# A two-layer graph network on one core: cells and last layer rewritten, norms and scaled rows made behind the cells

## The chip, the cores and the metric

One Trainium2 chip, one of its cores. The metric is the device time of one execution in microseconds (us). Engines: TensorE (PE; its weight loads are shown as PEld), VectorE (DVE), ScalarE (ACT), GpSimd (POOL) and SyncE (SP, here only an issuer of DMAs).

## What is computed

4096 nodes with 128 features (x) and a dense 4096x4096 adjacency that is almost all zeros. Layer 0 is a gated graph network with two GRU cells, layer 1 a normalized graph convolution; each ends with a sum with its input and a layer norm:

```python
x = _layernorm(x + _L0_gnn_ref(x, adj, adj, ...), axis=-1)
x = _layernorm(x + _L1_gnn_ref(x, adj, L1_gnn_W), axis=-1)
# in layer 0
edge_output = _gru_cell(node_support, h, edge_Wih, edge_Whh, edge_bih, edge_bhh)
node_output = _gru_cell(edge_support, h, node_Wih, node_Whh, node_bih, node_bhh)
return de[:, None] * edge_output + dn[:, None] * node_output
# _gru_cell
r = jax.nn.sigmoid(ir + hr)
z = jax.nn.sigmoid(iz + hz)
n = jnp.tanh(inn + r * hn)
return (1.0 - z) * n + z * hstate
# layer 1
A_hat = adj + jnp.eye(adj.shape[0], dtype=adj.dtype)
d_inv_sqrt = jnp.sum(A_hat, axis=1) ** (-0.5)
A_norm = d_inv_sqrt[:, None] * A_hat * d_inv_sqrt[None, :]
out = A_norm @ (x @ W.T)
return jax.nn.relu(out)
```

## The kernel before

The program has three parts, one after the other: the score phase (neighbour sums and attention scores), the attention phase (edge support) and `update_phase`, line 1247, the only one whose work the change alters. The first two leave the neighbour sums, the edge support and the row sums of the adjacency (`row_parts`) in DRAM.

`update_phase` does two things.

**The cells.** 8 chunks of 512 nodes, features on the partitions. For each chunk SyncE loads `inputs` (three 256 KB tiles: sums, support, x) and `state` (x again). ScalarE rounds the inputs (`high_inputs`), VectorE makes what the rounding left (`low_inputs`), and TensorE multiplies with rounded and low weights, three matmuls for each product, first the edge cell, then the node cell: 18 of 128x512 each (`gate_sum`, `new_sums`). For each cell ScalarE makes the gates (`gate_values`), VectorE the argument of the new state (`gate`), ScalarE its tanh (`new_state`), GpSimd the difference to the old state (`state_change`), VectorE the blend (`blend`). GpSimd adds both cells (`add_cells`), TensorE transposes the sum to rows, two chunks later, into the PSUM bank `turned` (`turn`), which is a gate bank of the node cell, VectorE scales it with the diagonal and adds x (`mix`), and takes statistics (`row_stats`). The orders are written out by hand in each engine's `cells` or `chunk`. TensorE starts when `w_low_ready` is set (line 1821); `w_low` (line 1610) is made after a wait for the load of `x_rows` (line 1608), the 2 MB of x in rows.

**Between.** The last turns and mixes, then the moments of all 32 row tiles (lines 1680 to 1688), variance, row sums (1690 to 1694), roots on ScalarE (1530, 1531), one reciprocal (1696).

**The last layer.** 8 chunks of 512 columns. For each chunk 8 groups: SyncE loads 1 MB of the adjacency (`adj_t`, four slots, line 1420), ScalarE rounds it (`high`, four slots, line 1567), VectorE makes the rest (`low`, four slots, `split_low`, line 1598), TensorE multiplies 4 row tiles with it, three matmuls each (lines 1851 to 1853). Chunk 0 also makes the rows for all chunks, four row tiles ahead of each group: norm (`norm_rows`, line 1705), scaled and rounded on ScalarE (line 1536), the rest on VectorE (`scaled_rest`, line 1712). After 8 groups TensorE adds the chunk's own rows (line 1860), which GpSimd has summed (`own_rows`, line 1470). The end of a chunk is worked off within the next: `gather_end` on ScalarE, `rows_out` on TensorE (line 1837, after group 1), relu on ScalarE (group 4), `second_mix` on VectorE (after group 5: sum, statistics, aggregates, variance), a root on ScalarE (line 1554), `second_norm` on VectorE (after group 7), store by SyncE.

## Time and profile before

| what | us |
|---|---|
| median of 3 runs | 1587.07 (1581.97 to 1587.08) |
| profiled execution, its own time | 1587.7 |
| its span, first to last instruction | 1585.9 |
| first load of `update_phase` issued | 1244.68 |
| first matmul of the cells | 1263.59 |
| last edge blend done, next instruction | 1354.24 |
| first matmul of the last layer | 1368.97 |
| first matmul of its second chunk | 1404.29 |

Times within the profile count from the start of the span. Engine rows name the line of the kernel. A timeline row gives the start, the length and, in brackets, how long the engine had been idle and who released it; for "x4" the length spans four instructions that overlap a little. The PSUM banks `gates` are shown as p_gate, also in the last layer.

### The profile page before, as it was taken

The numbers are of one execution on the slowest core, as the hardware profiler recorded it, in microseconds if no ns is written. First come the engines' busy times: TensorE is split into PE (matmuls) and PEld (weight loads), VectorE is DVE, ScalarE is ACT, GpSimd is POOL, SyncE is SP. The second block draws the span as 40 slices with busy tenths as digits, with TensorE's granted clock in tenths as the row PEclk, the third lists the DMA queues.
The fourth block names the chain that finished last, engine by engine and source line by source line (L and its number), as shares of the span: only waits on it lengthen the run. The fifth ranks groups of instructions, "written<-read, shape, count | busy, mean of one in ns | idle before, by whom it ended". The sixth has DMA issues, their size and how long they took to land. (4 is left out here: it accounts for less than half of the span.)

```text
span 1585.9 us, 19060 instructions
## 1 busy us (share of the span) xinstructions
PE 1369.5 (86%) x6272; PEld 941.7 (59%) x6272; DVE 1341.6 (85%) x1235; ACT 1106.9 (70%) x1058; POOL 599.1 (38%) x468
## 2 busy tenths in 40 slices
PE   6999999359989999899899899898988388489997
PEld 5655555226656666566566566665655266368786
DVE  4888888549999999998999999999998178987886
ACT  5988999177777777777777777777655165666674
POOL 0000000015557557557566566566665033120000
PEclk9999999769999999999999999999999599699999
DMA  7877777454545545455455455453221534389894
GB/s 284 278 274 263 279 271 258 119 230 145 160 146 159 165 148 159 154 160 157 155 158 161 154 159 166 151 162 120 80 87 54 160 98 148 109 298 353 324 379 179
DMA packets 71891, 295.93 MB, mean 187 GB/s; under 512 B 8812, under 2 KB 14444, under 8 KB 53916
## 3 DMA queue, kind: packets, MB, share of 16 engines
q1 hardware_dynamic: 68108, 288.41, 54.1%
q10 hardware_dynamic: 3696, 6.46, 1.1%
q8 instruction: 42, 0.69, 0.2%
q14 instruction: 45, 0.37, 0.1%
HBM read 288.38 MB, written 6.46 MB: 186 GB/s over the span
## 5 line engine op out<-in xcount | busy, mean ns | idle before, releaser
L702 POOL TENSOR_TENSOR p_weighted_low<-p_weighted,p_weighted_high 128x512 fp32r<-128x512 f32 x384 | 497.1, 1310 | 350.0 <-ACT p_weighted_high L807 350.0
L807 ACT CAST p_weighted_high<-p_weighted 128x1536 fp32r<-128x1536 f32 x256 | 378.5, 1479 | 223.3 <-DVE p_weighted L979 216.4
L979 DVE TENSOR_TENSOR p_weighted<-p_ps_look,p_adj_t 128x1536 f32<-128x1536 f32 x256 | 449.5, 1756 | 60.9 <-DVE p_weighted_low L988 38.3
L988 DVE TENSOR_TENSOR p_weighted_low<-p_weighted,p_weighted_high 128x1024 fp32r<-128x1024 f32 (+1 forms) x256 | 355.5, 1389 | 0.4 <-ACT p_weighted_high L807 0.4
L1151 PE MATMUL p_ps_gathered<-p_weighted_high,x_high 128*128 128x512 f32 x768 | 246.1, 422 | 0.1
L1151 PE MATMUL p_ps_gathered<-p_weighted_low,x_high 128*128 128x512 f32 x768 | 228.1, 398 | 2.5 <-POOL p_weighted_low L702 2.0
L1151 PE MATMUL p_ps_gathered<-p_weighted_high,x_low 128*128 128x512 f32 x768 | 229.2, 400 | 0.0
L1140 PE MATMUL p_ps_look<-p_chosen,p_table 32*128 32x512 f32 x768 | 129.3, 497 | 75.6 <-DVE p_weighted L979 74.7
L322 DVE TENSOR_TENSOR p_low<-p_adj_t,p_high 128x2048 fp32r<-128x2048 f32 x64 | 146.3, 2286 | 34.5 <-PE p_ps_masks L405 31.9
L1151 PEld LDWEIGHTS p_ps_gathered<-p_weighted_high,x_high 128*128 128x128 f32 x768 | 135.3, 190 | 62.7 <-issue 35.2
L1151 PEld LDWEIGHTS p_ps_gathered<-p_weighted_low,x_high 128*128 128x128 f32 x768 | 145.7, 190 | 40.4 <-POOL p_weighted_low L702 2.9
L1151 PEld LDWEIGHTS p_ps_gathered<-p_weighted_high,x_low 128*128 128x128 f32 x768 | 146.3, 191 | 34.8
L1598 DVE TENSOR_TENSOR p_low<-p_adj_t,p_high 128x2048 fp32r<-128x2048 f32 x64 | 144.4, 2288 | 25.4 <-ACT p_high L1567 25.4
L1140 PEld LDWEIGHTS p_ps_look<-p_chosen,p_table 32*128 32x128 f32 x768 | 48.4, 182 | 168.3 <-DVE p_weighted L979 156.8
L694 POOL TENSOR_TENSOR p_adj_t<-p_adj_t,p_off_diag 128x128 f32<-128x128 f32 x32 | 22.0, 708 | 333.9 <-DMA p_adj_t<-in_adj_c 333.9
L792 ACT ACTIVATE p_mask<-p_adj_t 128x1024 fp32r<-128x1024 f32 x128 | 134.2, 1055 | 12.3 <-POOL p_adj_t L694 9.6
L1567 ACT CAST p_high<-p_adj_t 128x2048 fp32r<-128x2048 f32 x63 | 119.4, 1910 | 27.6 <-DMA p_adj_t<-in_adj_c 25.2
L213 ACT CAST p_high<-p_adj_t 128x2048 fp32r<-128x2048 f32 x64 | 121.3, 1896 | 22.9 <-DVE p_scores L306 17.3
L797 ACT ACTIVATE p_stage<-p_stage 128x1024 f32<-128x1024 f32 x128 | 135.1, 1056 | 0.0
L214 ACT ACTIVATE p_signs<-p_adj_t 128x2048 bf16<-128x2048 f32 x64 | 121.9, 1905 | 0.0
L1851 PE MATMUL p_gate<-p_high,p_scaled_high 128*128 128x512 f32 x256 | 103.5, 404 | 20.4 <-DVE p_scaled_low L1712 10.8
L395 PE MATMUL p_ps_sums<-p_high,x_high 128*128 128x512 f32 x256 | 108.9, 425 | 12.4 <-DVE p_negative L325 12.4
(147 smaller groups left out, 1825.8 us busy)
## 6 DMA issues: line engine op xcount, KB each, us to landing
p_adj_t<-in_adj_c SPq DMA_DIRECT2D x138, 1024.0 KB, 5.3
p_stage<-in_adj SPq DMA_DIRECT2D x128, 512.0 KB, 3.9
p_adj_t<-in_adj_c SPq DMA_DIRECT2D x108, 512.0 KB, 3.6
p_diag<-in_diag_row ACTq DMA_DIRECT2D x8, 256.0 KB, 4.0
p_x_cols<-in_x_cols SPq DMA_DIRECT2D x1, 2048.0 KB, 8.0
neighbour_sums<-p_sums ACTq DMA_DIRECT2D x8, 256.0 KB, 4.0
edge_support<-p_support_t ACTq DMA_DIRECT2D x8, 256.0 KB, 2.2
p_inputs<-neighbour_sums SPq DMA_DIRECT2D x8, 256.0 KB, 2.9
```

What stands on the lines that cost most here:

```text
L213: nc.scalar.copy(high[:, slot], adj_t[:, slot]).then_inc(high_ready, 1)
L214: nc.scalar.activation(signs[:, slot], adj_t[:, slot], ACT.Sign).then_inc(signs_ready, 1)
L322: nc.vector.tensor_tensor(low[:, g % 2], adj_t[:, slot], high[:, slot].bitcast(F32), ALU.subtract)
L702: nc.gpsimd.tensor_tensor(weighted_low[:, m % LEAD, h], weighted[:, m % LEAD, h], weighted_high[:, m % LEAD, h].bitcast(F32), ALU.subtract) \
L792: nc.scalar.activation(mask[:, i % MASKS], adj_t[:, i % ADJ], ACT.Sign).then_inc(masked, 1)
L797: nc.scalar.activation(stage[:, r % 2], stage[:, r % 2], ACT.Copy, accum_out=row_parts[:, part, t:t + 1]).then_inc(rows_summed, 1)
L807: nc.scalar.copy(weighted_high[:, m % LEAD], weighted[:, m % LEAD]).then_inc(high_ready, 1)
L979: nc.vector.tensor_tensor(weighted[:, m % LEAD], ps_look[:], adj_t[:, i % ADJ, k].unsqueeze(1).broadcast_to([P, HEADS, CHUNK]), ALU.mult). ...
L988: nc.vector.tensor_tensor(weighted_low[:, m % LEAD, heads], weighted[:, m % LEAD, heads], weighted_high[:, m % LEAD, heads].bitcast(F32), ...
L1140: last = nc.tensor.matmul(ps_look[:, h], table[rows, t * P:(t + 1) * P], chosen[rows, c % 2], start=True, stop=True)
L1151: return nc.tensor.matmul(ps_gathered[h][:], x[:, t, :], of[:, slot, h], start=first and t == 0, stop=final and t == LAST)
L1598: nc.vector.tensor_tensor(low[:, slot], adj_t[:, slot], high[:, slot].bitcast(F32), ALU.subtract).then_inc(low_ready, 1)
```

## The change

In `update_phase`:

- The loads of x rows go into `mixed` itself, and `w_low` doesn't wait for them. Biases, identity, diagonal, row sums and w1 are loaded by ScalarE's queue. SyncE issues x rows and six adjacency groups right after the inputs of chunks 0 and 1; the inputs and the state of chunks 2 to 7 follow.
- Aggregates, norm and scaled rows of a chunk are made in the cells' loop, two and three chunks behind the cells. Roots and reciprocals are replaced by the power -0.5 on GpSimd, for the cells, the row sums and the second norm.
- The last three chunks' mixes, norms and scaled rows are interleaved with the first three groups of the last layer.
- `adj_t` has six slots instead of four, `low` two instead of four and no longer shares memory with the cells' tiles.
- Loops over chunks are written out. Semaphores of the attention phase's other branch are shared with those of the branch taken.

```diff
+        ADJ = 6
+        RING = 4
+        LOWS = 2
+        LAST_TURN = GROUPS * CHUNKS
...
-        adj_t = sbuf("p3_adj_t", [P, RING, GROUP, CHUNK])
+        adj_t = sbuf("p3_adj_t", [P, ADJ, GROUP, CHUNK])
+        low = sbuf("p3_low", [P, LOWS, GROUP, CHUNK], F32R)
...
+            def load_adj(n):
+                c, g = divmod(n, GROUPS)
+                wait(sync, low_ready, n - ADJ + 1)
+                sync.dma_start(adj_t[:, n % ADJ], io["adj_c"][c, g]).then_inc(in_adj[n % ADJ], 16)
...
+                sync.dma_start(w[:, c, IN], io[f"{cell}_w_in"]).then_inc(in_w, 16)
+                sync.dma_start(w[:, c, OF_STATE], io[f"{cell}_w_state"]).then_inc(in_w, 16)
+            load_state(0)
+            load_inputs(1)
+            load_state(1)
+            sync.dma_start(mixed[:], io["x"].rearrange("(t p) h -> p t h", p=P)).then_inc(in_x_rows, 16)
+            for n in range(ADJ):
+                load_adj(n)
+            for c in range(2, CHUNKS):
+                load_inputs(c)
+                load_state(c)
+            for n in range(ADJ, LAST_TURN):
+                c, g = divmod(n, GROUPS)
+                load_adj(n)
+                if c >= 2 and g == 4:
+                    store(c - 2)
+            store(CHUNKS - 2)
+            store(CHUNKS - 1)
...
+            def invert_deviation(c):
+                pool.wait_ge(moments_ready, c + 1)
+                at = slice(c * ROWS, (c + 1) * ROWS)
+                nc.gpsimd.tensor_scalar(variance[:, at], moments[:, at, 1], EPS, None, ALU.add) \
+                  .then_inc(variance_ready, 1)
+                pool.wait_ge(variance_ready, c + 1)
+                nc.gpsimd.tensor_tensor(inverse[:, at], variance[:, at], power[:, 0:ROWS], ALU.pow) \
...
+            def invert_second(c):
+                pool.wait_ge(second_moments_ready, c + 1)
+                wait(pool, result_ready, c)
+                nc.gpsimd.tensor_scalar(second_variance[:], second_moments[:, :, 1], EPS, None, ALU.add) \
+                  .then_inc(second_variance_ready, 1)
+                pool.wait_ge(second_variance_ready, c + 1)
+                nc.gpsimd.tensor_tensor(second_inverse[:], second_variance[:], power[:, 0:ROWS], ALU.pow) \
...
+            for c in range(CHUNKS):
+                if c:
+                    state_change(CELLS * c - 1, NODE, 1 - c % 2)
+                    add_cells(c - 1)
+                if c >= 2:
+                    invert_deviation(c - 2)
+                pool.wait_ge(in_state[c % 2], 16 * (c // 2 + 1))
+                state_change(CELLS * c, EDGE, c % 2)
+                if c == 1:
+                    invert_degree()
+            state_change(CELLS * CHUNKS - 1, NODE, 1)
+            add_cells(CHUNKS - 1)
+            invert_deviation(CHUNKS - 2)
+            invert_deviation(CHUNKS - 1)
             own_rows(0)
-            with pool.Fori(1, CHUNKS) as c:
+            for c in range(1, CHUNKS):
                 own_rows(c)
+                invert_second(c - 1)
+            invert_second(CHUNKS - 1)
...
+            def scale_rows(c):
+                act.wait_ge(degree_ready, 1)
+                act.wait_ge(normed, c + 1)
+                for t in rows_of(c):
+                    last = nc.scalar.activation(scaled_high[:, t], mixed[:, t], ACT.Copy, scale=degree[:, t:t + 1])
+                last.then_inc(scaled_high_ready, 1)
+
+            def round_adj(n):
+                act.wait_ge(in_adj[n % ADJ], 16 * (n // ADJ + 1))
+                if n < RING:
+                    act.wait_ge(gates_summed, CELLS * CHUNKS)
+                    act.wait_ge(inputs_low_ready, CHUNKS)
+                else:
+                    act.wait_ge(group_done, n - RING + 1)
+                nc.scalar.copy(high[:, n % RING], adj_t[:, n % ADJ]).then_inc(high_ready, 1)
...
+            act.wait_ge(in_w, 64)
+            nc.scalar.copy(w_high[:], w[:]).then_inc(w_high_ready, 1)
+            act.dma_start(bias_in[:, EDGE], io["edge_bias_in"]).then_inc(in_bias, 16)
+            act.dma_start(bias_state[:, EDGE], io["edge_bias_state"]).then_inc(in_bias, 16)
+            act.dma_start(bias_in[:, NODE], io["node_bias_in"]).then_inc(in_bias, 16)
+            act.dma_start(bias_state[:, NODE], io["node_bias_state"]).then_inc(in_bias, 16)
+            act.dma_start(identity[:], io["identity"]).then_inc(in_rest, 16)
+            act.dma_start(diag[:], io["diag_cols"]).then_inc(in_rest, 16)
+            act.dma_start(row_parts[:], dram["row_parts"]).then_inc(in_rest, 16)
+            act.dma_start(w1[:], io["w1_t"]).then_inc(in_w1, 16)
+            act.wait_ge(bias_ready, 1)
+            for c in range(CHUNKS):
                 n = CELLS * c
+                if c < CHUNKS - 1:
+                    high_inputs(c + 1)
+                if c:
                     new_state(n - 1, NODE)
                 gate_values(n, EDGE)
+                if c >= 3:
+                    scale_rows(c - 3)
                 new_state(n, EDGE)
                 gate_values(n + 1, NODE)
+            round_adj(0)
             new_state(CELLS * CHUNKS - 1, NODE)
+            scale_rows(CHUNKS - 3)
+            round_adj(1)
+            scale_rows(CHUNKS - 2)
+            round_adj(2)
+            scale_rows(CHUNKS - 1)
+            for n in range(3, LAST_TURN):
+                c, g = divmod(n, GROUPS)
+                round_adj(n)
+                if c and g == 1:
+                    gather_end(c - 1)
+                if c and g == 4:
+                    positive(c - 1)
+            gather_end(CHUNKS - 1)
+            positive(CHUNKS - 1)
...
+            def split_low(n):
                 dve.wait_ge(high_ready, n + 1)
+                wait(dve, group_done, n - LOWS + 1)
+                nc.vector.tensor_tensor(low[:, n % LOWS], adj_t[:, n % ADJ], high[:, n % RING].bitcast(F32),
                                         ALU.subtract).then_inc(low_ready, 1)
...
+            low_inputs(0)
+            dve.wait_ge(w_high_ready, 1)
+            nc.vector.tensor_tensor(w_low[:], w[:], w_high[:].bitcast(F32), ALU.subtract) \
+              .then_inc(w_low_ready, 1)
+            dve.wait_ge(in_bias, 64)
+            nc.vector.tensor_tensor(bias_sum[:], bias_in[:], bias_state[:], ALU.add).then_inc(bias_step, 1)
+            nc.vector.tensor_scalar(bias_state_half[:], bias_state[:], 0.5, None, ALU.mult).then_inc(bias_step, 1)
+            dve.wait_ge(bias_step, 2)
+            nc.vector.tensor_scalar(bias_half[:], bias_sum[:], 0.5, None, ALU.mult).then_inc(bias_ready, 1)
+
+            for c in range(CHUNKS):
+                n = CELLS * c
+                if c < CHUNKS - 1:
+                    low_inputs(c + 1)
+                if c == 1:
+                    add_row_parts()
+                    dve.wait_ge(in_x_rows, 16)
+                if c >= 3:
+                    scaled_rest(c - 3)
+                if c >= 2:
+                    mix(c - 2)
+                gate(n, EDGE)
+                if c:
+                    blend(c - 1, n - 1, NODE)
+                if c >= 2:
+                    row_stats(c - 2)
+                gate(n + 1, NODE)
+                if c >= 2:
+                    norm(c - 2)
+                blend(c, n, EDGE)
+            split_low(0)
+            blend(CHUNKS - 1, CELLS * CHUNKS - 1, NODE)
+            mix(CHUNKS - 2)
+            row_stats(CHUNKS - 2)
+            scaled_rest(CHUNKS - 3)
+            norm(CHUNKS - 2)
+            split_low(1)
+            mix(CHUNKS - 1)
+            row_stats(CHUNKS - 1)
+            scaled_rest(CHUNKS - 2)
+            norm(CHUNKS - 1)
+            split_low(2)
+            scaled_rest(CHUNKS - 1)
+            for n in range(3, LAST_TURN):
+                c, g = divmod(n, GROUPS)
+                split_low(n)
+                if c and g == 5:
+                    second_mix(c - 1)
+                if c and g == 7:
+                    second_norm(c - 1)
             second_mix(CHUNKS - 1)
+            second_norm(CHUNKS - 1)
...
+            pe.wait_ge(w_low_ready, 1)
+            for c in range(CHUNKS):
+                if c == 2:
+                    pe.wait_ge(in_rest, 48)
+                chunk(c)
+            pe.wait_ge(act_gates, CELLS * CHUNKS - 1)
+            pe.wait_ge(pre_ready, CELLS * CHUNKS - 1)
+            sum_group(0)
+            pe.wait_ge(act_gates, CELLS * CHUNKS)
+            turn(CHUNKS - 2)
+            sum_group(1)
+            turn(CHUNKS - 1)
             pe.wait_ge(in_w1, 16)
+            for n in range(2, LAST_TURN):
+                c, g = divmod(n, GROUPS)
+                sum_group(n)
+                if c and g == 1:
+                    rows_out(c - 1)
+                if g == GROUPS - 1:
+                    add_own(c)
+            rows_out(CHUNKS - 1)
```

## Rows read from the trace of the kernel before

**Rows 1.** Page, busy time, share of the span and instructions of each engine

```profile
PE 1369.5 (86%) x6272; PEld 941.7 (59%) x6272; DVE 1341.6 (85%) x1235; ACT 1106.9 (70%) x1058; POOL 599.1 (38%) x468
```

**Rows 2.** Timeline, start of the update phase: start, length, engine, line, instruction [idle before]

```profile
1244.68 0.33 SPq L1376 DMA_DIRECT2D p_inputs<-neighbour_sums  x1
...
1252.42 5.46 SPq L1376 DMA_DIRECT2D p_inputs<-neighbour_sums  x1
...
1261.73 1.76 DVE L1610 TENSOR_TENSOR p_w_low<-p_w,p_w_high 128x1536 fp32r<-128x1536 f32 x1 [8.05 <-DMA p_x_rows<-in_x]
...
1263.59 0.76 PE L1785 MATMUL p_gate<-p_inputs_high,p_w_high 128*128 128x512 f32 x1 [22.25 <-DVE p_w_low L1610]
...
1276.01 1.48 ACT L1483 CAST p_inputs_high<-p_inputs 128x1536 fp32r<-128x1536 f32 x1
```

**Rows 3.** Stretches: length, busy time of each engine, granted clock, DMA share, GB/s

```profile
1257.00:1259.00 2.00, 0.00 (x0) 0.00 (x0) 0.00 (x0) 0.00 (x0) 0.00 (x0) 0.50 1.07 292
1342.00:1344.00 2.00, 2.00 (x12) 1.67 (x11) 1.50 (x3) 1.20 (x2) 1.51 (x2) 1.00 1.00 422
1357.00:1366.00 9.00, 1.08 (x4) 0.71 (x4) 8.41 (x51) 0.35 (x2) 0.00 (x0) 0.50 0.34 117
```

**Rows 4.** Timeline of VectorE, one chunk of the cells

```profile
1299.28 1.70 DVE L1629 SCALAR_TENSOR_TENSOR p_cell_out<-p_scaled,p_new 128x512 f32<-128x512 f32 x1
1300.90 1.75 DVE L1589 TENSOR_TENSOR p_inputs_low<-p_inputs,p_inputs_high 128x1536 fp32r<-128x1536 f32 x1
...
1309.62 0.69 DVE L1625 SCALAR_TENSOR_TENSOR p_scaled<-p_update,p_change 128x512 f32<-128x512 f32 x1 [0.47 <-POOL p_change L1441]
...
1311.96 1.75 DVE L1589 TENSOR_TENSOR p_inputs_low<-p_inputs,p_inputs_high 128x1536 fp32r<-128x1536 f32 x1
```

**Rows 5.** Groups by line: count, busy us, mean ns, idle before

```profile
L1712 DVE SCALAR_TENSOR_TENSOR p_scaled_low<-p_mixed,p_inverse,p_scaled_high 128x128 fp32r<-128x128 f32 x32 | 9.1, 344 | 0.0
L1705 DVE TENSOR_SCALAR p_mixed<-p_mixed,p_moments,p_inverse 128x128 f32<-128x128 f32 x32 | 8.8, 341 | 0.0
...
L694 POOL TENSOR_TENSOR p_adj_t<-p_adj_t,p_off_diag 128x128 f32<-128x128 f32 x32 | 22.0, 708 | 333.9 <-DMA p_adj_t<-in_adj_c 333.9
...
L1447 POOL TENSOR_TENSOR p_both<-p_cell_out 128x512 f32<-128x512 f32 x8 | 10.3, 1286 | 41.4 <-DVE p_cell_out L1629 41.4
```

**Rows 6.** Timeline, from the last edge blend to the second chunk

```profile
1354.24 0.68 DVE L1625 SCALAR_TENSOR_TENSOR p_scaled<-p_update,p_change 128x512 f32<-128x512 f32 x1
...
1368.97 0.76 PE L1851 MATMUL p_gate<-p_high,p_scaled_high 128*128 128x512 f32 x1 [10.76 <-DVE p_scaled_low L1712]
...
1374.05 0.39 PE L1851 MATMUL p_gate<-p_high,p_scaled_high 128*128 128x512 f32 x1
...
1395.67 7.65 POOL L1470 TENSOR_TENSOR p_own<-p_scaled_high,p_scaled_low 128x512 f32<-128x512 f32 x1 [38.69 <-DVE p_scaled_low L1712]
...
1404.29 0.57 PE L1851 MATMUL p_gate<-p_high,p_scaled_high 128*128 128x512 f32 x1
```

**Rows 7.** Stretches, chunks 1 to 7 of the last layer, between own rows

```profile
1453.52:1479.57 26.05, 24.21 (x114) 19.64 (x113) 20.54 (x24) 16.90 (x15) 1.42 (x1) 1.00 0.91 329
...
1529.24:1552.81 23.57, 23.57 (x114) 19.80 (x113) 21.31 (x24) 16.96 (x15) 1.92 (x1) 1.00 0.98 368
...
sum 171.44, PE 167.71 PEld 139.15 DVE 143.53 ACT 114.03 POOL 11.89; mean PE 23.96 PEld 19.88 DVE 20.50 ACT 16.29 POOL 1.70
```

**Rows 8.** Waits in chunks 1 to 7: who, for whom, us, times, longest

```profile
ACT p_high L1567 <- DMA p_adj_t<-in_adj_c: 25.2, 32, 2.1
```

**Rows 9.** Timeline, chunk 6 of the last layer

```profile
1528.80 0.48 PE L1851 MATMUL p_gate<-p_high,p_scaled_high 128*128 128x512 f32 x1
...
1534.34 1.05 PE L1837 MATMUL p_gate<-p_w,p_gathered 128*128 128x128 f32 x8
...
1540.81 0.68 DVE L1719 TENSOR_TENSOR p_second<-p_relu,p_mixed 128x512 f32<-128x512 f32 x1
...
1542.54 0.38 DVE L1727 BATCH_NORM_AGGREGATE p_moments<-p_stats 128x2 f32<-128x6 f32 x4
```

458 lines of the change are left out of this document (134 added, 324 removed).

## The prediction

> **What bounds the kernel now.** First the page: TensorE is busy 86% of the span and VectorE 85% [rows 1], which says little, as the stages have different limits. The change touches only the last 341 us, so I read these by timeline. The update phase begins at 1244.68; TensorE starts at 1263.59, once VectorE has made the low weights at 1261.73, and that instruction waited 8.05 us for the 2 MB load of x_rows [rows 2]. The cells run at one chunk per 11.06 us (low inputs at 1300.90, again at 1311.96), paced by VectorE: beside its work there are two idles of just under 0.5 us (the one before the blend is shown) and one instruction of 1.70 us that otherwise takes 0.69 [rows 4]. The first chunk of the last layer lasts from TensorE's start at 1368.97 to 1404.29 [rows 6]; VectorE paces it with norms, scaled rows and low parts in one queue. The other seven chunks take 23.57 us when TensorE paces them, three of them longer (one of 26.05 us is shown), and 171.4 us together [rows 7]. In the slow ones ScalarE waits for the adjacency, 25.2 us in all [rows 8].
>
> I sum against the profiled execution, 1587.7 us (span 1585.9, 1.8 around it); the median of the three runs is 0.6 lower.
>
> **Edits costed at nothing.** Shared semaphores of the attention phase belong to a branch that isn't taken. Loops written out change no work. x read into `mixed` saves memory. The table load for the roots had 9 us of waiting behind it. `row_parts`, `diag` and `identity` come over ScalarE's queue long before their use.
>
> **1. Start of the phase.** The low weights no longer wait for x_rows. The four weight loads are issued about 1 us earlier, so ScalarE's rounding and VectorE's subtraction follow on each other, with the subtraction at about 1253.0 instead of 1261.73. TensorE starts at 1254.9: 8.7 us gained. The biases now come from ScalarE, eight issues of about SyncE's length (0.33 us [rows 2]); they land near 1258.6 and the first gates are wanted at 1261.4, so they are hidden. But SyncE now issues, ahead of the inputs of chunk 2: x (2.1 MB) and six adjacency loads (6.3 MB). No wait holds these back. ScalarE took the inputs of chunk 2 at 1276.01 [rows 2]; 8.7 us earlier is 1267.3, and it waits for them in front of everything else of its chunk, with VectorE's low inputs behind it. When do they land? Small packets, x among them, moved at 292 GB/s, the adjacency at 422 GB/s [rows 3]. 2.9 MB of inputs, states and weights at some 320 GB/s from 1246 on, 9.0 us; x 7.2; the six 15.0; the inputs 2.0; and some 0.8 for the landing: about 1280. So 12.7 us of the stage are a new stall, and ScalarE is 4.0 us later than before. Next, the load of the state of chunk 2 (a wait for two changes) now stands ahead of the inputs of chunk 3 on SyncE; that puts them 10 us after the stall's end where they are wanted after 8. Half of that is made up by VectorE work already done. Start: **+4.5**, between 0 (everything at 422 GB/s) and +9.
>
> A rule on order: the 5.46 us that SyncE spent on the one issue after x_rows [rows 2] shows a full queue, not its order. The Trainium skill (DMA: Bandwidth & Descriptors, Queues, rings and completion order) says that each DMA engine consumes one issuer's descriptors in ring order and takes turns between issuers; by it the inputs can't pass the six loads. If they did, rival C would hold.
>
> **2. Cells.** VectorE gets, per chunk, four norms and four scaled rests, 1.04 us each set as they follow on each other (means 341 and 344 ns, overlapping) [rows 5], and four aggregates, 0.4 [rows 9]: 2.5 us. The idle of 0.46 before the gates goes. The other, before the blend, doesn't: GpSimd now makes two powers' instructions between `both` and `change`. They are not in the trace. The nearest below is GpSimd's 128x128 product, 0.71 on average, above that its 128x512 sum, 1.3 [rows 5]. The line through both meets zero columns at 0.5; I take 0.5 each for 4 columns, with two wakes of 0.1 (VectorE to TensorE, 1263.49 to 1263.59 [rows 2]) 1.2 together; the norm starts 0.5 late for it, and `change` runs into `scaled`, as it now does into `cell_out` (the 1.70). Per chunk 2.5 - 0.4 + 0.5 = 2.6 to 2.7. Five chunks have all of it, the first of six lacks the scaled rest: 5 x 2.7 + 1.6 = **+15**. ScalarE's scaling (1.3 us) fits in its idle time. Bounds: all idle and all port time absorb it, +1 (rival B); powers of 1.3 us each and a scaled rest that waits for ScalarE's late gates, +24.
>
> On the port: rows 6 show `own` held for 7.65 us, exactly until three low parts had ended, where it takes 1.3 otherwise. The Trainium skill (SBUF — State Buffer, Who interferes with whom) calls the pair of ports of VectorE and GpSimd an exclusive lock held for an instruction and adds that `tensor_scalar` can take it as well in a two-port mode. By that, the four norms would block with `change`, 1.1 us more a chunk, and the sum would be 7 higher. No row here shows it; I leave it out.
>
> **3. From the last blend of the edge cell (1354.24, called 0) to TensorE's second chunk.** Before: 1404.29, so 50.05 [rows 6]. After, on paper: low(0) 0 to 2.3; TensorE takes group 0 before turn(6), and it does so at 1.2 GHz after idling, as before (twelve matmuls from 1368.97 to 1374.05 and the last's end: 5.2 us; granted clock 0.50 ahead of it [rows 3]), then the turn: 8.6. Here VectorE, done with the blend at 3.6, is late: mix(6) waits. Mix, statistics, aggregates 2.5, scaled rest 1.0, powers 1.3, norm 1.0: low(1) starts at 14.5. Group 1 waits for it, turn(7) waits for group 1 (22.1 + 1.0), mix(7) for the turn: low(2) starts at 29.0, group 2 at 31.4, at 1.2 GHz again, group 3 at 36.6, then 2.73 a group (1528.80 to 1534.34 for two [rows 9]) and 0.8 for own rows: 51.1. One transfer of work to the cells, but three groups and two turns in line. **+1**, between -4 and +6; bounds from VectorE's work alone (rival B) give -15.
>
> **4. Seven chunks.** `low` has two slots instead of four, so low(n) may start only when group n-2 is done: start of group n-1 plus 0.3. 2.29 and a wake make 2.7 of 2.73: TensorE still paces, with nothing to spare. Then second_mix stands between low(5) and low(6) and takes 2.1 us (from 1540.81 to the aggregates' end at 1542.92 [rows 9]). With group 3's start as 0: low(5) 3.0 to 5.3, mix to 7.3, low(6) to 9.6, group 6 at 9.75 instead of 8.19: 1.55 us lost. low(6) and low(7) run back to back to 11.8 and lock GpSimd's powers out; VectorE waits 1.3 for them, norm 1.0, low(8) at 14.2, its group at 16.6 against 16.1: 0.5 lost. GpSimd's own rows fall into the slack beside rows_out. 23.57 + 2.05 = 25.6 a chunk; seven make 179.5 against 171.4: **+8**. The six adjacency slots are counted in this: no chunk waits for data at 8.4 MB in 25.6 us. Bounds: -6 without any loss (7 x 23.6), +16 if powers take 1.3 us each.
>
> **5. End.** Two GpSimd instructions instead of ScalarE's root and two small ones of VectorE: **+0.7**, 0 to 2.
>
> **Sum.** 4.5 + 15 + 1 + 8 + 0.7 = +29; 1587.7 + 29.2 = 1616.9, less 0.6 for the median: 1616.
>
> **Rivals.**
> A. Powers on GpSimd are dear, 3 us rather than 0.5. Six cell chunks get 2.5 each, the two at the transition too, seven chunks 2.5: about +37, 1653. Against: the operands have 4 columns; for: no row shows the function.
> B. Faster. VectorE's new work takes the place of its waiting instead of adding to it. Place: its queue in the cells, the transition, and the low ring. Price: cells +1 (0.93 idle and 1.0 of port time against 2.5), transition -15 (18 us of VectorE work until low(3) in place of 31), chunks -6. With the start +4.5 and 0.7 that is -15: 1572. It decides from the point where a cell chunk stays under 11.5 us and mix(6) finds its turn done. Against: rows 4 show only 0.93 idle, and TensorE's order puts the turn behind a group. Half of it (cells +1, transition -15, chunks +8) is -1: no change.
> C. The six loads don't hold back the inputs of chunk 2: the start is -8.7, the sum +16, 1603. It would also do if they were quicker.
> D. The change doesn't do what it says: no overlap arises, since group 0 alone runs before the turn. That is in my forecast; it is why the transition gives nothing.
>
> **Chances.** Forecast (1600 to 1635, C at its lower side) 0.63, of it C 0.13; A 0.12; B whole 0.12; B half, or small terms that cancel, 0.13. A measurement of this kernel tells about 0.5% (8 us) from no change. Faster 0.12, same 0.13, slower 0.75. Range: the sum of the lower bounds without B is near 1590 and of the upper near 1640; both ends together are unlikely, but they leave the tails of B and A to the outside: 1588 to 1640.
>
> **What would show it.** TensorE's first matmul of the phase 9 us earlier, and then ScalarE's rounding of chunk 2's inputs after a wait of over 10 us for a DMA; cell chunks of 13.5 to 14; two waits of VectorE for turns (about 5 and 6 us) after the last cells; in each later chunk a TensorE stall of 1.5 us before group 6, and the ScalarE wait for adjacency gone. Wrong if cell chunks stay at 11 to 12, if the inputs come by 1268, or if no stall follows second_mix; a GpSimd power of over 1 us speaks for A.

## The result, and the profile after

The changed kernel takes **1618.5 us** (median of four runs, 1616.2 to 1620.5) against 1587.1: 1.0209 times the time before, 95% interval 1.019 to 1.0227. The forecast was 1616. The sum came out nearly right, but three of its five terms were off, and they offset each other, which is luck. (One run of the kernel before took 7192.85 us and is left out; its cause is not known.)

The page of the changed kernel, engines as in [rows 1]: the busy times move by 12 us at most, except GpSimd's, which grows by 56.

```profile
PE 1381.4 (85%) x6272; PEld 949.3 (59%) x6272; DVE 1342.8 (83%) x1216; ACT 1102.3 (68%) x1047; POOL 655.1 (40%) x503
```

The same instants as in [rows 2], timeline of the start of the phase (which began at 1245.46 here, 0.8 later than before):

```profile
1252.24 10.43 SPq L1395 DMA_DIRECT2D p_adj_t<-in_adj_c  x6
...
1256.16 0.80 PE L1744 MATMUL p_gate<-p_inputs_high,p_w_high 128*128 128x512 f32 x1 [14.04 <-DVE p_w_low L1681]
...
1262.52 0.17 DVE L1684 TENSOR_TENSOR p_bias_sum<-p_bias_in,p_bias_state 128x6 f32<-128x6 f32 x1 [6.42 <-DMA p_bias_state<-in_node_bias_state]
...
1282.48 1.47 ACT L1498 CAST p_inputs_high<-p_inputs 128x1536 fp32r<-128x1536 f32 x1 [12.31 <-DMA p_inputs<-in_x_cols]
...
1292.00 1.48 ACT L1498 CAST p_inputs_high<-p_inputs 128x1536 fp32r<-128x1536 f32 x1 [1.33 <-DMA p_inputs<-in_x_cols]
```

TensorE starts 7.4 us sooner than in [rows 2], 8.2 if both are counted from the start of the phase. Then ScalarE waits 12.31 us for the inputs of chunk 2, so it rounds them 6.5 us later than before (5.7 from the start of the phase).

One cell chunk on VectorE, for comparison with [rows 4], and GpSimd beside it:

```profile
1323.26 1.75 DVE L1590 TENSOR_TENSOR p_inputs_low<-p_inputs,p_inputs_high 128x1536 fp32r<-128x1536 f32 x1
1325.74 1.14 DVE L1652 SCALAR_TENSOR_TENSOR p_scaled_low<-p_mixed,p_degree,p_scaled_high 128x128 fp32r<-128x128 f32 x4 [0.73 <-ACT p_scaled_high L1521]
...
1332.81 0.69 DVE L1603 SCALAR_TENSOR_TENSOR p_gated<-p_reset,p_half_state 128x512 f32<-128x512 f32 x1 [1.05 <-ACT p_update L1507]
1333.54 0.69 DVE L1607 TENSOR_TENSOR p_pre<-p_gate,p_gated 128x512 f32<-128x512 f32 x1
1334.15 2.34 DVE L1645 TENSOR_SCALAR p_mixed<-p_mixed,p_moments,p_inverse 128x128 f32<-128x128 f32 x4
...
1337.13 0.69 DVE L1616 SCALAR_TENSOR_TENSOR p_cell_out<-p_scaled,p_new 128x512 f32<-128x512 f32 x1
1337.74 1.75 DVE L1590 TENSOR_TENSOR p_inputs_low<-p_inputs,p_inputs_high 128x1536 fp32r<-128x1536 f32 x1
```

```profile
1332.21 1.04 POOL L1452 TENSOR_TENSOR p_inverse<-p_variance,p_power 128x4 f32<-128x4 f32 x1
1333.22 1.44 POOL L1430 TENSOR_TENSOR p_change<-p_state,p_new 128x512 f32<-128x512 f32 x1
1335.07 1.34 POOL L1430 TENSOR_TENSOR p_change<-p_state,p_new 128x512 f32<-128x512 f32 x1 [0.41 <-ACT p_new L1514]
```

This chunk lasts 14.48 us where one lasted 11.06; the chunks around it take 14.5 to 14.8. Three things can be seen: two idles of VectorE for ScalarE (0.73 and 1.05), a norm of 2.34 us beside GpSimd's two changes (1.11 where GpSimd is idle), and a `cell_out` back at 0.69 where [rows 4] had 1.70.

Two waits stand outside this chunk: one in chunk 2, behind the power of the degrees on GpSimd, and one in the last chunk (GpSimd, then VectorE):

```profile
1293.51 5.81 POOL L1444 TENSOR_TENSOR p_degree<-p_row_sum,p_power 128x32 f32<-128x32 f32 x1
```

```profile
1300.61 0.69 DVE L1612 SCALAR_TENSOR_TENSOR p_scaled<-p_update,p_change 128x512 f32<-128x512 f32 x1 [2.42 <-POOL p_change L1430]
...
1369.47 1.14 DVE L1652 SCALAR_TENSOR_TENSOR p_scaled_low<-p_mixed,p_degree,p_scaled_high 128x128 fp32r<-128x128 f32 x4 [2.40 <-ACT p_scaled_high L1521]
```

The transition, as in [rows 6]:

```profile
1381.42 2.28 DVE L1597 TENSOR_TENSOR p_low<-p_adj_t,p_high 128x2048 fp32r<-128x2048 f32 x1
...
1383.84 0.77 PE L1800 MATMUL p_gate<-p_high,p_scaled_high 128*128 128x512 f32 x1 [9.21 <-DVE p_low L1597]
...
1389.43 1.12 DVE L1628 SCALAR_TENSOR_TENSOR p_mixed<-p_gate,p_diag,p_mixed 128x128 f32<-128x128 f32 x4 [4.41 <-PE p_gate L1760]
...
1402.84 1.13 DVE L1628 SCALAR_TENSOR_TENSOR p_mixed<-p_gate,p_diag,p_mixed 128x128 f32<-128x128 f32 x4 [5.95 <-PE p_gate L1760]
...
1430.89 0.48 PE L1800 MATMUL p_gate<-p_high,p_scaled_high 128*128 128x512 f32 x1
```

1430.89 less 1381.42 is 49.47 us, against 50.05. VectorE waits for both turns, as forecast. Group 0 runs at the lower clock, 1.2 GHz (granted clock 0.50 from 1384 to 1388, matmuls 0.43 us apart; in chunk 1 it is 1.00, 2.4 GHz, and they are 0.23 apart), after 9.21 us in which TensorE idled.

The seven chunks, to set beside [rows 7] (stretches; first, last, sum), and the waits that answer [rows 8]:

```profile
1431.20:1456.20 25.00, 23.93 (x113) 19.59 (x112) 20.47 (x22) 16.51 (x14) 7.62 (x3) 1.00 0.88 310
...
1582.20:1607.20 25.00, 23.94 (x112) 19.49 (x111) 18.41 (x20) 12.66 (x11) 8.08 (x3) 1.00 0.34 131
sum 176.00, PE 168.37 PEld 137.51 DVE 143.59 ACT 111.67 POOL 56.08; mean PE 24.05 PEld 19.64 DVE 20.51 ACT 15.95 POOL 8.01
```

```profile
DVE p_low L1597 <- PE p_gate L1802: 23.4, 29, 1.3
ACT p_high L1531 <- PE p_gate L1802: 15.3, 19, 1.0
...
PE p_gate L1800 <- DVE p_low L1597: 7.6, 7, 1.2
```

ScalarE's 25.2 us of waiting for adjacency are gone, and TensorE waits once a chunk instead, about 1.1 us. Where it does, in chunk 1 (timeline of TensorE, VectorE and GpSimd):

```profile
1445.25 0.69 DVE L1659 TENSOR_TENSOR p_second<-p_relu,p_mixed 128x512 f32<-128x512 f32 x1
...
1447.17 4.46 DVE L1597 TENSOR_TENSOR p_low<-p_adj_t,p_high 128x2048 fp32r<-128x2048 f32 x2
```

```profile
1449.49 0.50 PE L1800 MATMUL p_gate<-p_high,p_scaled_high 128*128 128x512 f32 x1 [1.07 <-DVE p_low L1597]
```

```profile
1447.35 2.17 POOL L1465 TENSOR_SCALAR p_variance<-p_moments 128x4 f32<-128x4 f32 x1 [13.55 <-DVE p_moments L1667]
1449.60 2.93 POOL L1468 TENSOR_TENSOR p_inverse<-p_variance,p_power 128x4 f32<-128x4 f32 x1
```

**Where the 31.7 us of span went** (1617.6 less 1585.9). Before the phase +0.8, which is no part of the change. Start, to ScalarE's rounding for chunk 3: +5.8 (1285.43 to 1292.00, less 0.8). Cells, from there to the end of the last edge blend: +20.6 (68.81 to 89.42). Transition -0.6. Seven chunks +4.6. End +0.5.

### The profile page after: what moved, and what is told of

It reads as the page before. It is cut to its first block and busy times, and to the rows that moved or that the text cites. A ratio compares the mean times of both kernels' runs of the same rounds, so it can differ in the third digit from the quotient of the medians.

```text
span 1617.6 us, 18591 instructions
## 1 busy us (share of the span) xinstructions
PE 1381.4 (85%) x6272; PEld 949.3 (59%) x6272; DVE 1342.8 (83%) x1216; ACT 1102.3 (68%) x1047; POOL 655.1 (40%) x503
## 5 line engine op out<-in xcount | busy, mean ns | idle before, releaser
L990 DVE TENSOR_TENSOR p_weighted_low<-p_weighted,p_weighted_high 128x1024 fp32r<-128x1024 f32 (+1 forms) x256 | 355.4, 1388 | 0.4 <-ACT p_weighted_high L809 0.4
L1153 PEld LDWEIGHTS p_ps_gathered<-p_weighted_high,x_high 128*128 128x128 f32 x768 | 135.2, 190 | 62.8 <-issue 34.5
L395 PE MATMUL p_ps_sums<-p_high,x_high 128*128 128x512 f32 x256 | 109.0, 426 | 12.4 <-DVE p_negative L325 12.4
```

Of the source, the lines that this page charges most:

```text
L990: nc.vector.tensor_tensor(weighted_low[:, m % LEAD, heads], weighted[:, m % LEAD, heads], weighted_high[:, m % LEAD, heads].bitcast(F32), ...
L1153: return nc.tensor.matmul(ps_gathered[h][:], x[:, t, :], of[:, slot, h], start=first and t == 0, stop=final and t == LAST)
```

## The experiments

Eleven are altered forms of the changed kernel, one (the kernel before with one part of the change) is a form of the other. The earlier phases vary by some us from execution to execution (the update phase began between 1240.4 and 1246.2 in these profiles), so beside each ratio stands the **length of the update phase** in the profiled execution: span less start of phase. It is 341.2 us in the kernel before and 372.1 in the changed one, whose ratio was 1.0209. Each ratio is to runs of the kernel before on the same chip; the lengths are of one execution each, on several chips. In the seven executions of the changed kernel's forms whose start is the same, the low inputs of chunk 2 began 38.5 to 39.3 us after the start of the phase, so differences in length below about 1 us say nothing.

| run | ratio to before (95%) | phase, us | to changed |
|---|---|---|---|
| inputs ahead of adjacency | 1.0134 (1.0098 to 1.0169) | 360.3 | -11.9 |
| other form of norm | 1.0217 (1.0189 to 1.0245) | 373.8 | +1.7 |
| degrees a chunk sooner | 1.0195 (1.0164 to 1.0225) | 370.9 | -1.2 |
| turns ahead of groups | 1.0141 (1.011 to 1.0171) | 363.0 | -9.2 |
| three low slots | 1.0125 (1.0107 to 1.0142) | 358.9 | -13.2 |
| rest behind the mix | 1.0204 (1.0189 to 1.0218) | 370.5 | -1.6 |
| norm behind the blend | 1.02 (1.0186 to 1.0214) | 370.5 | -1.7 |
| before, with early w_low | 0.9984 (0.9969 to 0.9998) | 337.8 | |
| norm and powers late | 1.0187 (1.0164 to 1.021) | 367.1 | -5.0 |
| the same, and the rest | 1.0167 (1.0143 to 1.0192) | 363.9 | -8.2 |
| all orders mended | 0.9944 (0.9924 to 0.9965) | 329.2 | -43.0 |
| statistics beside the change | 0.9991 (0.9977 to 1.0005) | 338.7 | -33.4 |

### The start: who holds the inputs of chunk 2

```diff
+load_inputs(2)
 sync.dma_start(mixed[:], io["x"]...)
+load_inputs(3)
+load_state(2)
 for n in range(ADJ):
     load_adj(n)
-for c in range(2, CHUNKS):
+load_state(3)
+for c in range(4, CHUNKS):
```

> The changed kernel with one part altered: SyncE issues the three loads of the inputs of chunk 2 (and then those of chunk 3) ahead of the six adjacency loads instead of behind them. In the changed kernel ScalarE waited 12.31 us for the inputs of chunk 2 (high_inputs(2) at 1282.48). Theory of the start term (the six adjacency loads hold that transfer back): that wait falls to under 1 us, high_inputs(2) begins 11 to 12 us sooner, near 1271, and the kernel is 9 to 12 us shorter, about 1608, a ratio to the kernel before near 1.014. Rival (the transfer is held back by whatever else is in flight, the rows of x and the bandwidth, or the cells of chunks 1 and 2 are limited elsewhere): high_inputs(2) moves by under 4 us, or the time is regained by waits within the next two chunks, and the kernel is 0 to 4 us shorter.

ScalarE rounds the inputs of chunk 2 at 1269.48, with no wait ahead of it (timeline of this run):

```profile
1269.48 1.49 ACT L1502 CAST p_inputs_high<-p_inputs 128x1536 fp32r<-128x1536 f32 x1
```

The low inputs of chunk 2 come 26.1 us after the start of the phase instead of 38.5, and the gain is kept to the end: the phase is 11.9 us shorter. The edit puts these inputs ahead of x's 2 MB too, so by itself it doesn't say which of the loads held them. The run with five adjacency loads ahead instead of six (below) does: one load of 1 MB less, and ScalarE rounds them 2.5 us sooner (34.5 us after the start of the phase, not 37.0), which is what 1 MB takes at the 422 GB/s of [rows 3]. The six loads do hold the transfer back, so rival C has fallen.

The other side of the same stretch is the early subtraction alone, in the kernel before:

```diff
-dve.wait_ge(in_x_rows, 16)
 dve.wait_ge(w_high_ready, 1)
 nc.vector.tensor_tensor(w_low[:], ...)
 ...
+if former and not mixes:
+    dve.wait_ge(in_x_rows, 16)
```

> The kernel before the change with one part of it alone: the low weights no longer wait for the 2 MB load of x's rows; that wait stands ahead of the first mix. The prediction priced this at 8.7 us gained. Theory one (as priced): TensorE starts near 1255 instead of 1263.6 and all that follows is 8.7 us earlier, 1578, a ratio of 0.9945. Theory two (the inputs of chunk 1 also come behind x here and ScalarE's rounding of them, at 1263.81, stands ahead of the first gates in its queue): the gates start at about 1265.3 instead of 1270.07 and the gain is 4 to 5 us, ratio near 0.997.

ScalarE, then TensorE (timelines of this run; its phase began at 1240.91):

```profile
1259.90 1.48 ACT L1483 CAST p_inputs_high<-p_inputs 128x1536 fp32r<-128x1536 f32 x1 [8.27 <-DMA p_inputs<-in_x_cols]
1261.28 0.68 ACT L1494 ACTIVATE p_reset<-p_gate,p_bias_half 128x512 f32<-128x512 f32 x1
```

```profile
1253.52 0.77 PE L1786 MATMUL p_gate<-p_inputs_high,p_w_high 128*128 128x512 f32 x1 [15.94 <-DVE p_w_low L1609]
```

TensorE does start 12.6 us after the start of the phase instead of 18.9, but the first gates stand behind the rounding of chunk 1's inputs, which wait for x's rows. The first low part of the last layer comes 4.6 us sooner (108.2 after 112.8 us of the phase), not 8.7, and the phase is 3.4 us shorter: nearest theory two, if less than its 4 to 5. The start was bounded by two waits that stand behind the same load, and taking one away leaves the other. In the run before this one, which has chunk 1's inputs ahead of x's rows as well, the first gates come 8.1 us sooner than in the kernel before (17.3 us after the start of the phase against 25.4; here 20.4).

### The cells: the same work in other orders

First the form of the norm:

```diff
-nc.vector.tensor_scalar(mixed[:, t], mixed[:, t], moments[:, t, 0:1], inverse[:, t:t + 1], ALU.subtract, ALU.mult)
+nc.vector.scalar_tensor_tensor(mixed[:, t], mixed[:, t], moments[:, t, 0:1],
+                               inverse[:, t:t + 1].to_broadcast([P, H]), ALU.subtract, ALU.mult)
```

> The changed kernel with norm(c) written as scalar_tensor_tensor (the inverse deviation broadcast along the row as second tensor) in place of tensor_scalar, same order, same values. In the changed kernel the four tensor_scalar of a norm in the cells took 2.1 to 2.3 us where they took 1.11 in the kernel before, each time beside GpSimd's change. Theory (tensor_scalar on VectorE and GpSimd's tensor_tensor keep each other out of the SBUF port that they share): the four take 1.1 to 1.4 us although GpSimd's change still runs beside them, a cell chunk is about 1 us shorter (14.6 to 13.6), and the kernel is 4 to 8 us shorter, about 1612, ratio near 1.017. Rival (the norm is slow for another reason, such as its operands or the semaphore before it, or the chunk is held by ScalarE's and GpSimd's chain so that a shorter norm turns into waiting): the norm stays over 2 us, or the chunks stay at 14.5 or more and the kernel changes by under 2 us.

```profile
1314.69 2.49 DVE L1645 SCALAR_TENSOR_TENSOR p_mixed<-p_mixed,p_moments,p_inverse 128x128 f32<-128x128 f32 x4
```

The other form takes just as long beside the change (2.49 us; 1.14 where GpSimd is idle), and the forecast of 4 to 8 us less missed (the phase is 1.7 longer). But the run doesn't tell the two theories apart: my alternative form reads two tensors of SBUF, which by the Trainium skill (SBUF — State Buffer, Who interferes with whom; more below) is enough to collide. The place of the norm can:

```diff
+blend(c, n, EDGE)
 if c >= 2:
     norm(c - 2)
-blend(c, n, EDGE)
```

> The changed kernel with norm(c) moved behind the edge cell's blend, where GpSimd idles, instead of ahead of it, where GpSimd makes its two changes. Theory (the lengthening is a shared port: whichever VectorE instruction with its operands in SBUF stands beside GpSimd's change loses the time): the norm falls from 2.3 to 1.1 us, but the blend's cell_out, now beside the node cell's change, grows from 0.69 to about 1.7 us, and the chunk and the kernel stay within 2 us. Rival one (it is the norm's form that blocks, as tensor_scalar alone): the norm falls to 1.1 us and nothing else grows, 5 to 7 us gained. Rival two (the norm stood in time in which the blend waits for the change anyhow): an idle before the blend of about 0.5 us appears and the kernel is 3 to 6 us longer.

VectorE in this run:

```profile
1330.65 0.69 DVE L1612 SCALAR_TENSOR_TENSOR p_scaled<-p_update,p_change 128x512 f32<-128x512 f32 x1 [0.81 <-POOL p_change L1430]
1331.38 1.66 DVE L1616 SCALAR_TENSOR_TENSOR p_cell_out<-p_scaled,p_new 128x512 f32<-128x512 f32 x1
1332.96 1.10 DVE L1645 TENSOR_SCALAR p_mixed<-p_mixed,p_moments,p_inverse 128x128 f32<-128x128 f32 x4
```

The norm falls to 1.10, `cell_out` grows to 1.66, and the kernel stays within 2 us (later chunks of 13.8 to 13.9, but the first with a norm 15.9 where it was 14.6): **the lost microsecond belongs to GpSimd's change, not to the norm**. The Trainium skill (SBUF — State Buffer, Who interferes with whom) says that VectorE contends with a reading GpSimd instruction when it takes two inputs from SBUF, or runs a two-port mode, and not with one SBUF input otherwise. The traces agree: `pre`, with one input in PSUM, keeps its 0.69 us beside the change at 1333.54, and the norms in both forms do not. Whether the first form runs in a two-port mode, no run here shows.

Then the idles for ScalarE:

```diff
-if c >= 3:
-    scaled_rest(c - 3)
 if c >= 2:
     mix(c - 2)
 gate(n, EDGE)
+if c >= 3:
+    scaled_rest(c - 3)
```

> The changed kernel with one step moved in VectorE's queue of the cells: the scaled rest of chunk c-3 stands behind the gates of the edge cell instead of ahead of the mix. In the changed kernel a cell chunk took 14.5 us and VectorE idled in it twice: 0.73 us before the scaled rest (for ScalarE's scaled rows) and 1.05 us before the gates of the node cell (for ScalarE's tanh, which waits for TensorE's last node sum, which waits for the mix). Theory (these two waits, not new work, are what the prediction's 2.7 a chunk lacks; both hang on the rest standing ahead of the mix): both go, the chunk takes 12.8 to 13.2 us over five chunks, and the kernel is 6 to 9 us shorter, about 1611, ratio near 1.016. Rival (ScalarE's and TensorE's chain from scaled to the next gates has its own length near 14.5 us, so the idle reappears at another instruction): chunks of 14.2 or more, kernel 0 to 2 us shorter.

```profile
1330.73 3.08 DVE L1645 TENSOR_SCALAR p_mixed<-p_mixed,p_moments,p_inverse 128x128 f32<-128x128 f32 x4 [0.52 <-POOL p_inverse L1452]
```

Both idles are gone, but most of it is regained: 0.52 us of waiting for the powers and a norm that now meets both changes. The chunk takes 13.99 us, not 13. My theory had named the right waits and missed what was next behind them: GpSimd's line of `both`, powers and changes. The next two runs move the powers.

```diff
-if c >= 2:
-    invert_deviation(c - 2)
 pool.wait_ge(in_state[c % 2], ...)
 state_change(CELLS * c, EDGE, c % 2)
+if c >= 2:
+    invert_deviation(c - 2)
```

> The changed kernel with the norm behind the edge blend (as in the run with that alone, where a cell chunk took 13.8 to 13.9 us and VectorE idled 0.81 us before the edge blend for GpSimd's change and 0.57 before the node gates) and, beyond it, GpSimd's inversion of the deviations moved behind its change of the edge cell, where it stood ahead of it. Theory (GpSimd's line of both, two instructions of powers and change is what the cells now wait for): the idle of 0.81 us before the blend goes, a chunk takes 12.9 to 13.3 us and the kernel is 3 to 5 us shorter than that run, ratio near 1.0175. Rival (the powers are beside the path; ScalarE's chain of gates sets the chunk): chunks stay at 13.7 or more and nothing is gained.

> The same as the run before it in this call, and the scaled rest behind the edge gates too. Alone, that last move took both waits of VectorE for ScalarE away, but an idle of 0.52 us for the powers and a norm of 3.08 us between two changes took their place, and the chunk stood at 13.98 us. Theory (VectorE's own work of about 11.5 us and about 1 us at the shared port are the floor once both orders are mended): chunks of 12.4 to 12.8 us, kernel 7 to 9 us shorter than the changed kernel, ratio near 1.016. Rival (VectorE, GpSimd and ScalarE form one ring of a fixed length, so that the second move gives nothing on top of the first): chunks as in the run with the powers moved, within 0.2 us.

With the norm late the powers' move brings 3.3 us more (phase 370.5 to 367.1; chunks of 13.3 to 13.6), and with the rest behind the mix as well another 3.2 (363.9; chunks of 13.22). In time both lie within what I expected, 3 to 5 and, in all, 7 to 9 us; the chunks are longer than I expected (12.9 to 13.3, then 12.4 to 12.8), as the norm, at 2.08 us, now stands beside the node cell's change. In this run and the three before it the first chunk with a norm takes 15.6 to 15.9 us, 0.9 to 1.3 more than in the changed kernel, and eats part of each gain; why is not shown. The 13.22 us are the least that this work took in these orders, 2.2 more than before the change.

The degrees' power apart:

```diff
-if c == 1:
+if c == 0:
     invert_degree()
...
-if c == 1:
-    add_row_parts()
...
 blend(c, n, EDGE)
+if c == 0:
+    add_row_parts()
```

> The changed kernel with the sum of the row parts (VectorE) and the inversion of the degrees (GpSimd, a power of 128x32 that took 5.81 us) made one chunk sooner, in the stretch where chunk 1 waits for the inputs of chunk 2. Theory (the degree power held GpSimd's change of chunk 1 back by some 2.4 us, which VectorE's scaled waited for): that wait of 2.42 us goes, the stall at the inputs of chunk 2 hides the power, and the kernel is 2 to 3 us shorter, about 1616, ratio near 1.019. Rival (its place does not matter, the cells there are held elsewhere): under 1 us either way. Against both: the landing of the row parts comes so late that GpSimd's first changes wait for it and the kernel is 1 us or more longer.

The wait of 2.42 us before `scaled` is gone; the phase is 1.2 us shorter. The start loses 1.1 of the 2.4 again in that execution, its inputs of chunk 2 landing later. The ratio moved by as little and shows nothing beyond its interval, so the gain of 2.4 us is read from the chunks alone (13.3 and 13.7 where they were 14.6 and 14.7).

Last, an attempt to give the change a harmless partner: the statistics stand behind the edge blend, the norm and the powers a chunk later. One more step moves, which the expectation doesn't name: the scaled rest, from behind the edge gates to behind the node blend. All else is as in the run with all orders mended, which is told below.

```diff
 low_inputs(c + 1)
+norm(c - 3)
 mix(c - 2)
 gate(n, EDGE)
-scaled_rest(c - 3)
 blend(c - 1, n - 1, NODE)
-row_stats(c - 2)
+scaled_rest(c - 3)
 gate(n + 1, NODE)
 blend(c, n, EDGE)
-norm(c - 2)
+row_stats(c - 2)
```

> The run with all orders mended, altered in the cells alone: the statistics of chunk c-2 stand behind the edge blend, beside GpSimd's change of the node cell, and the norm and the powers come a chunk later, the norm behind the low inputs, where GpSimd idles after its powers. In the run with all orders mended a cell chunk took 13.23 us, with the norm at 2.08 us beside the node cell's change where it takes 1.11 alone. Theory (the port costs about 1 us a chunk wherever a VectorE instruction with its tensors in SBUF stands beside the change, and the statistics, which only read, lose less): norm 1.1 us, statistics 0.87 as before, a chunk of 12.1 to 12.5 us, 3 to 5 us off the kernel in the cells, about 1570, ratio near 0.992. Rival (the loss moves on again, to the statistics, or a new wait for the powers or for ScalarE takes its place): chunks stay at 12.9 or more, kernel within 2 us of the run with all orders mended.

VectorE, then GpSimd, in this run:

```profile
1323.67 1.11 DVE L1650 TENSOR_SCALAR p_mixed<-p_mixed,p_moments,p_inverse 128x128 f32<-128x128 f32 x4 [1.24 <-POOL p_inverse L1456]
...
1328.38 3.19 DVE L1657 SCALAR_TENSOR_TENSOR p_scaled_low<-p_mixed,p_degree,p_scaled_high 128x128 fp32r<-128x128 f32 x4
...
1334.14 0.86 DVE L1640 BATCH_NORM_STATS2 p_stats<-p_mixed 128x6 f32<-128x128 f32 x4
```

```profile
1328.55 1.32 POOL L1440 TENSOR_TENSOR p_both<-p_cell_out 128x512 f32<-128x512 f32 x1 [4.91 <-DVE p_cell_out L1621]
1329.83 1.33 POOL L1434 TENSOR_TENSOR p_change<-p_state,p_new 128x512 f32<-128x512 f32 x1
...
1335.51 1.64 POOL L1453 TENSOR_SCALAR p_variance<-p_moments 128x4 f32<-128x4 f32 x1
```

The chunks come out as the rival has it. Norm and statistics behave as I said (1.11 and 0.86), but the scaled rest, now beside `both` and the edge change, takes 3.19 us (1.13 in the run with all orders mended), GpSimd's small add on 4 columns, 0.23 us elsewhere, takes 1.64 beside the low inputs, and VectorE waits 1.24 us for the powers. A chunk takes 14.65 us, and 9.6 of the mended kernel's gain are gone. As the rest was moved along with the others, the run does not show what statistics and norm alone would have brought.

### The transition: two transposes behind two groups

```diff
-sum_group(0)
 pe.wait_ge(act_gates, CELLS * CHUNKS)
 turn(CHUNKS - 2)
-sum_group(1)
+sum_group(0)
 turn(CHUNKS - 1)
+sum_group(1)
```

> The changed kernel with TensorE's order at the end of the cells altered: the transposes of chunk 6 ahead of the first group's sum and those of chunk 7 ahead of the second, where they stood behind them. In the changed kernel VectorE waited 4.41 us for the first and 5.95 us for the second transposes, TensorE had been idle 9.21 us before the first group and ran it at the lower clock. Theory (the transition is a chain VectorE, GpSimd, TensorE, and the two waits for transposes lie on it): both waits fall under 1.5 us, the norms of chunks 6 and 7 come 5 to 8 us sooner, and the kernel is 5 to 8 us shorter, about 1612, ratio near 1.017. Rival (the stretch is set by TensorE's own eight groups and the adjacency splits of VectorE, so that a shorter wait in front turns up as waiting behind): TensorE's second chunk begins under 2 us sooner and the kernel is 0 to 2 us shorter.

VectorE in this run (its low part 0 at 1377.26):

```profile
1380.79 1.12 DVE L1628 SCALAR_TENSOR_TENSOR p_mixed<-p_gate,p_diag,p_mixed 128x128 f32<-128x128 f32 x4
...
1388.15 1.12 DVE L1628 SCALAR_TENSOR_TENSOR p_mixed<-p_gate,p_diag,p_mixed 128x128 f32<-128x128 f32 x4
```

```profile
1416.90 0.48 PE L1800 MATMUL p_gate<-p_high,p_scaled_high 128*128 128x512 f32 x1
```

Neither mix waits any more, and TensorE begins the second chunk 39.6 us after the low part instead of 49.5. The two waits made 10.4 us, and 9.8 of them were on the path. Neither less work nor a better clock explains it: in this stretch TensorE is busy for 30.89 us against 30.85, VectorE for 33.08 against 33.23. The phase is 9.2 us shorter, more than the 5 to 8 expected.

### The seven chunks: how many low slots

```diff
-ADJ = 6
-LOWS = 2
+ADJ = 5
+LOWS = 3
```

> The changed kernel with three slots for the low parts and five for the adjacency, where it has two and six (the same memory in all). In the changed kernel each of the seven later chunks took 25.0 to 25.4 us, with TensorE waiting for low parts about once a chunk behind second_mix and the whole ring just keeping up. Theory (two low slots cost TensorE its reserve, so that second_mix and second_norm show on it): with three the low part stands ready, the chunks take 23.6 to 24.2 us and the kernel is 7 to 11 us shorter, about 1609, ratio near 1.015. Rival (the loss is not of the ring: VectorE's own work or the adjacency transfers, now one slot less ahead, set the pace): the chunks stay above 24.8, or ScalarE's waits for the adjacency come back, and the kernel changes by under 3 us.

VectorE in this run, from one second_mix to the next:

```profile
1439.32 0.68 DVE L1659 TENSOR_TENSOR p_second<-p_relu,p_mixed 128x512 f32<-128x512 f32 x1
...
1462.89 0.68 DVE L1659 TENSOR_TENSOR p_second<-p_relu,p_mixed 128x512 f32<-128x512 f32 x1
```

All chunks take 23.57 us, TensorE's own pace in [rows 7]; it waits for no low part in them, and ScalarE's waits for adjacency come back by 3.1 us in all, which nothing behind them feels. That is 7 x 1.57 = 11.0 us. The gain of 13.2 is larger than I expected because five loads instead of six stand ahead of the inputs of chunk 2: its low inputs come 36.0 us after the start of the phase, 2.5 sooner.

### All orders mended

The edits of start, transition, slots and cells together, the degrees' power in GpSimd's long idle of chunk 2, and the biases' loads issued first on ScalarE.

```diff
+act.dma_start(bias_in[:, EDGE], ...)
...
 high_inputs(0)
...
 state_change(CELLS * c - 1, NODE, 1 - c % 2)
+if c == 2:
+    invert_degree()
 add_cells(c - 1)
...
-if c == 1:
-    invert_degree()
```

> All orders mended at once in the changed kernel: inputs of chunks 2 and 3 ahead of the adjacency loads (gave 11.9 us alone), transposes ahead of the groups (11), three low slots and five adjacency slots (13.6, of them 11.2 in the seven chunks), norm, powers and scaled rest in the cells as in the run before it (5 to 8), the degrees' power in GpSimd's long idle of chunk 2 (2), the biases' loads issued first on ScalarE (1 to 2). Theory (the four losses lie in different stretches and add up): 1570 to 1578 us, ratio 0.990 to 0.995, shorter than the kernel before. Rival (they overlap: a shorter start or shorter cells are given back at the adjacency's transfers or at the transition): 1580 to 1590, no difference from the kernel before.

1574.1 us (1573.0 to 1577.0) against 1582.7 for the kernel before on the same chip: 0.9944, shorter by 0.6% with an interval that leaves out no change. The phase is 43.0 us shorter than the changed kernel's; the parts alone gave 11.9, 9.2, 13.2 (2.5 of them the start's again), 8.2 and 1.2, together 41.2. They add up, since they lie in different stretches.

## Why the prediction was right and where it was not

**Start: +4.5 forecast, +5.8 measured; mechanism shown.** The stall was put at 12.7 us and took 12.31, but that it fits so well is partly luck: ScalarE was ready for the inputs 2.1 us later than forecast (24.7 us after the start of the phase, against 22.6), and they came 1.7 later (37.0 against 35.3), which is most of the miss of 1.3. Moving the loads gave the time back, and dropping one of the six gave 2.5 us. Missed: the biases, "near 1258.6, so they are hidden", landed for VectorE at 1262.52 and held ScalarE's rounding for chunk 1 (a wait of 8.69 us). This cost nothing, as the stall followed; with the stall mended and the biases first, the low inputs of chunk 2 came no sooner (26.0 us after the start of the phase, against 26.1). The 8.7 us "gained" is a price for two edits: the early subtraction alone is worth 4.6, and the rest needs chunk 1's inputs ahead of x's rows (both together gave 8.1 at the first gates).

**Cells: +15 forecast, +20.6 measured. This is the step that failed**, though inside its bounds. I priced a chunk at 2.7; it cost 3.4. New work and port time were nearly as said: the norm took 1.2 us too much beside the changes, `cell_out` 1.0 less, so the port's price moved more than it grew. Missing were the idles for ScalarE, 0.73 and 1.05, which I had left to the upper bound as "a scaled rest that waits for ScalarE's late gates". They hang on VectorE's order: the rest stands ahead of the mix, TensorE's last node sum waits for the mix, ScalarE for that sum. The first of the six chunks, put at 1.6, cost 3.6: it paid for the degrees' power, 5.81 us in GpSimd's queue ahead of a change, which I did not price at all (a wait of 2.42 us). I had listed only the powers of 4 columns, at 0.5 us, and these took 1.04. The last chunk cost most, 14.4 us against 9.2: it has no inputs to split, so VectorE came to the scaled rest early and waited 2.40 us for ScalarE. The six chunks together lost 23.1 us; 2.5 come off, as VectorE's low inputs followed ScalarE's rounding for chunk 3 by 1.91 us where it had been 4.41.

**The port rule.** I left out a rule of the Trainium skill (SBUF — State Buffer, Who interferes with whom) by which the sum would be 7 higher, as no row showed it. The trace agrees with it as far as the norms go: beside the changes they took 1.0 to 1.2 us more, once 2.0. My sum without it was still the nearer on this point, as the same price had been paid already at `cell_out` [rows 4]. The changed kernel shows the exchange by itself, in its last chunk: there the norm takes 1.34 us and `cell_out` 1.64. The run with the norm behind the blend shows it in every chunk but the first with a norm.

**Transition: +1 forecast, -0.6 measured.** The two waits for turns came out at 4.41 and 5.95 against about 5 and 6. Most of the 1.6 is a step that was priced in line and ran in parallel: GpSimd made the powers beside the scaled rest, so that VectorE waited 0.67 and 0.66 us for them, where 1.3 were added each time. Rival D, no overlap here, was part of the forecast and is shown: with the transposes first, the stretch is 9.8 us shorter.

**Seven chunks: +8 forecast, +4.6 measured.** A chunk lost 1.57 us where 2.05 were forecast. The stall before group 6 was put at 1.55 us and took 1.07 (1.03 to 1.25 over the seven; in chunk 1 the starts of its matmuls lie 1.2 further apart than usual); the second, 0.5, hardly shows. I had "low(6) and low(7) run back to back" lock the powers out until the end of both; in fact GpSimd's first instruction ended at 1449.52, just after the first low part, and the power 0.9 us after the second, so that the norm waited 0.93 and not 1.3. The reference of 23.57 without ring loss was right: three slots give exactly that.

**End: +0.7 forecast, +0.5 measured.**

Of the rivals, B fell at its own point of decision (a chunk of 14.5, not under 11.5, and both turns late). A's price of 3 us fell at 1.04, though by my own sign (over 1 us) that is just on A's side, and the degrees' 5.81 are a share of it. C fell with the wait of 12.31 us. The errors, +1.3, +5.6, -1.6, -3.4 and -0.2, sum to +1.7. That the total is better than its parts is luck, not method.

What stays open: how far the cells could go with `change` on another engine was not tried, and of 13.22 us a chunk I can't say what share is still port time beyond the norm's 1.0.

## What to carry to other kernels

A change that moves work behind other work should be priced by the order in each queue: here a loss of 2% and a gain of 0.6% differ only in what was issued before what (six loads ahead of one, a group ahead of a transpose, a rest ahead of a mix) and in how one stock of memory was split between two rings. When one of two waits for the same thing is removed, look for the second before booking the gain. And when an instruction looks slow beside another engine, move it before blaming it: if its neighbour becomes slow instead, the cost belongs to the other engine.
